# Whole fp32 matmuls, thirteen held tables and two row buffers in a DLRM tower kernel

### What does this kernel compute?

```python
def reference(r_dense_features, ids, tbl_0, ..., W_top1, b_top1, W_top2, b_top2, W_top3):
    e = jnp.stack([tbl_0[ids[:, 0]], ..., tbl_25[ids[:, 25]]], axis=1)        # 2048 x 26 x 128
    combined = jnp.concatenate([r_dense_features[:, None, :], e], axis=1)     # 2048 x 27 x 128
    z = jnp.einsum('bfd,bgd->bfg', combined, combined)[:, iu, ju]             # 351 pairs, i < j
    h = jnp.concatenate([z, r_dense_features], axis=1)                        # 2048 x 479
    h = jnp.maximum(h @ W_top1 + b_top1, 0.0)                                 # 512
    h = jnp.maximum(h @ W_top2 + b_top2, 0.0)                                 # 256
    return h @ W_top3                                                         # 1
```

### Which lines change?

The held tables, the pairs, the dense features and layer 1's weights are no longer split into fp32r parts: each product is one matmul of fp32 operands, and the rounding copies, the subtractions and their tiles go. Thirteen tables are held instead of twelve, so 13 are gathered, in groups of 4, 3, 4 and 3 features (one of them the dense features). There are two buffers of rows and two of grams, one for each tile of a turn, and five one-hot buffers in place of four. GpSimd waits only for the transposes of the rows that it overwrites. ScalarE copies both halves of every gram; VectorE only compares. The cut diff:

```diff
-NUM_HOT = 12
+NUM_HOT = 13
-    SLOTS = 4
-    AHEAD = 4
+    SLOTS = 5
-    GROUPS = [list(range(g, min(g + 4, NR))) for g in range(0, NR, 4)]
+    ENDS = (0, 4, 7, 11, NR)
+    GROUPS = [list(range(a, b)) for a, b in zip(ENDS, ENDS[1:])]
-    HOT = [[f, f + 1] for f in range(0, NH - 2, 2)] + [[NH - 2], [NH - 1]]
+    HOT = [list(range(f, min(f + 2, NH))) for f in range(0, NH, 2)]
-    STEPS = (TILE0[:7] + [("round_pairs",)] + TILE0[7:] + [("layer", "1a"), ("gram", 0)] + TILE1[:1]
+    STEPS = (TILE0 + [("layer", "1a"), ("gram", 0)] + TILE1[:1]
...
-        rows = sb("rows", [P, NR, D])
+        rows = [sb(f"rows{t}", [P, NR, D]) for t in range(2)]
-        dense_hi = sb("dense_hi", [D, SB], fp32r)
-        dense_lo = sb("dense_lo", [D, SB], fp32r)
-        gram = sb("gram", [P, NJ * P])
+        dense_sb = sb("dense_sb", [D, SB])
+        gram = [sb(f"gram{t}", [P, NJ * P]) for t in range(2)]
-        hot_hi = sb("hot_hi", [P, NH, HC, D], fp32r)
-        onehot = [sb(f"onehot{n}", [P, HC, SB], fp32r) for n in range(SLOTS)]
+        held = sb("held", [P, NH, HC, D])
+        onehot = [sb(f"onehot{n}", [P, HC, SB]) for n in range(SLOTS)]
...
         def wait_rows_free(eng, s, t, g):
-            if t == 1:
-                wait_rows(eng, s, 0, g)
-            elif s > 0:
-                wait_rows(eng, s - 1, 1, g)
+            if s > 0:
+                wait_rows(eng, s - 1, t, g)
         def copy_gram(eng, copy, h, s, t, first):
-            if t == 1:
-                eng.wait_ge(pairs_in[0], MOVED * (s + 1))
-            elif not first:
-                eng.wait_ge(pairs_in[1], MOVED * s)
+            if not first:
+                eng.wait_ge(pairs_in[t], MOVED * s)
...
                         wait_rows_free(pool, s, t, g)
-                        if s > 0:
-                            wait_landed(s, t, g)
-                        if s > 0 and t == 0 and g == 1:
-                            pool.wait_ge(gram_done[1], 2 * s)
...
             dve.wait_ge(row_numbers, 1)
-            for f in range(SLOTS):
+            for f in range(NH):
                 compare(0, f, True)
-                rest(f)
-            turn(0, True, False)
-            with dve.Fori(1, TURNS - 1) as s:
-                turn(s, False, False)
-            turn(TURNS - 1, False, True)
-            rest_of_pairs(TURNS - 1)
+            with dve.Fori(1, TURNS) as s:
+                for f in range(NH):
+                    compare(s, f, False)
...
                     elif kind == "gram":
-                        copy_gram(act, copy, 0, s, *n, first)
+                        for h in range(2):
+                            copy_gram(act, copy, h, s, *n, first)
...
-                for m, f in enumerate(HOT[u]):
+                for f in HOT[u]:
                     pe.wait_ge(compared, NH * s + f + 1)
-                    for part in (hot_hi, hot_lo):
-                        if first:
-                            pe.wait_ge(hot_rounded if part is hot_hi else hot_split, f + 1)
-                        for c in range(HC):
-                            mm = nc.tensor.matmul(psum[:, bank, m * SB:(m + 1) * SB],
-                                                  part[0:HP_ROWS, f, c, :],
-                                                  onehot[f % SLOTS][0:HP_ROWS, c, :],
-                                                  start=(part is hot_hi and c == 0),
-                                                  stop=(part is hot_lo and c == HC - 1))
+                    if first:
+                        pe.wait_ge(held_in[f], 32)
+                    for c in range(HC):
+                        mm = nc.tensor.matmul(psum[:, bank, (f % 2) * SB:(f % 2 + 1) * SB],
+                                              held[0:HP_ROWS, f, c, :], onehot[f % SLOTS][0:HP_ROWS, c, :],
+                                              start=(c == 0), stop=(c == HC - 1))
                     mm.then_inc(hot_done, 1)
...
-                if n == 0:
-                    rows_in, x_hi, x_lo = D, dense_hi[:, :], dense_lo[:, :]
-                else:
-                    rows_in, x_hi, x_lo = FILL[z], pairs_hi[0:FILL[z], z, :], pairs_lo[0:FILL[z], z, :]
-                w_hi, w_lo = (w[0:rows_in, z, c * P:(c + 1) * P] for w in (w1_hi, w1_lo))
-                nc.tensor.matmul(o, w_hi, x_hi, start=(n == 0), stop=False)
-                nc.tensor.matmul(o, w_hi, x_lo, start=False, stop=False)
-                return nc.tensor.matmul(o, w_lo, x_hi, start=False, stop=(n == ZC))
+                rows_in, x = (D, dense_sb[:, :]) if n == 0 else (FILL[z], pairs[0:FILL[z], z, :])
+                return nc.tensor.matmul(o, w1_sb[0:rows_in, z, c * P:(c + 1) * P], x, start=(n == 0), stop=(n == ZC))
```

More of the change, by code:

```diff
@@ L3 @@
 from contextlib import ExitStack
-NUM_HOT = 12
+NUM_HOT = 13
 def dlrm_tower(nc, ids, dense, tables, ident, hot_ids, hot_tables, hot_rows, w1, b1, w2, b2, w3, out):
     fp32 = mybir.dt.float32
-    fp32r = mybir.dt.float32r
     i16 = mybir.dt.int16
@@ L36, in dlrm_tower @@
     ZC = len(FILL)
-    ZP = max(FILL)
     MOVED = 16 * len(PIECES)
     RELUS = C1 + C2
-    GROUPS = [list(range(g, min(g + 4, NR))) for g in range(0, NR, 4)]
+    ENDS = (0, 4, 7, 11, NR)
+    GROUPS = [list(range(a, b)) for a, b in zip(ENDS, ENDS[1:])]
     NG = len(GROUPS)
     IDS_A = SLOTS
-    HOT = [[f, f + 1] for f in range(0, NH - 2, 2)] + [[NH - 2], [NH - 1]]
+    HOT = [list(range(f, min(f + 2, NH))) for f in range(0, NH, 2)]
     assert NG == 4 and len(HOT) == 7 and C1 == 4 and C2 == 2
@@ L66, in sem @@
             return ctx.enter_context(nc.semaphore(name))
[L69 to L75, removed]
         idx = sb("idx", [P, TILES, NC], i32)
-        rows = sb("rows", [P, NR, D])
+        rows = [sb(f"rows{t}", [P, NR, D]) for t in range(2)]
         feats = sb("feats", [D, 2, P, NF])
-        dense_hi = sb("dense_hi", [D, SB], fp32r)
-        dense_lo = sb("dense_lo", [D, SB], fp32r)
-        gram = sb("gram", [P, NJ * P])
+        dense_sb = sb("dense_sb", [D, SB])
+        gram = [sb(f"gram{t}", [P, NJ * P]) for t in range(2)]
         pairs = sb("pairs", [P, ZC, SB])
-        pairs_lo = pairs[:, :, :].bitcast(fp32r)
-        pairs_hi = sb("pairs_hi", [P, ZC, SB], fp32r)
         h1 = sb("h1", [P, C1, SB])
@@ L90, in dlrm_tower @@
         ident_sb = sb("ident_sb", [P, P])
-        w1_hi = sb("w1_hi", [P, ZC + 1, N1], fp32r)
+        w1_sb = sb("w1_sb", [P, ZC + 1, N1])
         w2_sb = sb("w2_sb", [P, C1, N2])
@@ L95, in dlrm_tower @@
         b2_sb = sb("b2_sb", [P, C2])
-        hot_hi = sb("hot_hi", [P, NH, HC, D], fp32r)
-        onehot = [sb(f"onehot{n}", [P, HC, SB], fp32r) for n in range(SLOTS)]
+        held = sb("held", [P, NH, HC, D])
+        onehot = [sb(f"onehot{n}", [P, HC, SB]) for n in range(SLOTS)]
         hot_rows_sb = sb("hot_rows_sb", [P, HC])
         ids_b = sb("ids_b", [P, NH, SB], i16)
-        y = gram[64:65, 0:TURNS * SB]
+        y = gram[0][64:65, 0:TURNS * SB]
         psum = ctx.enter_context(nc.psum_tensor("psum", [P, 8, 512], fp32))
@@ L111, in dlrm_tower @@
         gathered = [[sem(f"gathered{t}_{g}") for g in range(NG)] for t in range(2)]
-        gathered_last = [[sem(f"gathered_last{t}_{g}") for g in range(NG)] for t in range(2)]
-        raw_in = [sem(f"raw_in{f}") for f in range(NH)]
+        held_in = [sem(f"held_in{f}") for f in range(NH)]
         ids_in = [sem(f"ids_in{n}") for n in range(2)]
@@ L117, in dlrm_tower @@
         weights_in = sem("weights_in")
[L118 to L127, removed]
+        w1_in = sem("w1_in")
+        dense_copied = sem("dense_copied")
         row_numbers = sem("row_numbers")
@@ L157, in wait_rows_free @@
         def wait_rows_free(eng, s, t, g):
-            if t == 1:
-                wait_rows(eng, s, 0, g)
-            elif s > 0:
-                wait_rows(eng, s - 1, 1, g)
-        def wait_gathered(eng, s, t, g):
-            eng.wait_ge(gathered[t][g], 16 * (sum(f > 0 for f in GROUPS[g]) - 1) * (s + 1))
-        def copy_gram(eng, copy, h, s, t, first):
-            dst = gram[0:NJ, :].rearrange("i (j q h k) -> i j q h k", j=NJ, q=4, h=2)
-            if t == 1:
-                eng.wait_ge(pairs_in[0], MOVED * (s + 1))
-            elif not first:
-                eng.wait_ge(pairs_in[1], MOVED * s)
+            if s > 0:
+                wait_rows(eng, s - 1, t, g)
+        def copy_gram(eng, copy, h, s, t, first):
+            dst = gram[t][0:NJ, :].rearrange("i (j q h k) -> i j q h k", j=NJ, q=4, h=2)
+            if not first:
+                eng.wait_ge(pairs_in[t], MOVED * s)
             eng.wait_ge(gram_done[h], 2 * s + t + 1)
@@ L183, in move_pairs @@
                 eng.dma_start(pairs[p0:p0 + n * w, c, t * P:(t + 1) * P],
-                              gram[0:n, (j0 - 1) * P:(j0 - 1 + w) * P].rearrange(
+                              gram[t][0:n, (j0 - 1) * P:(j0 - 1 + w) * P].rearrange(
                                   "i (j b) -> i j b", j=w)).then_inc(pairs_in[t], 16)
@@ L201, in load_dense @@
```

(98 more changed lines are left out.)

### What does the profiler show before the change?

One profiled execution on the slowest core, in us unless ns is written; L12 is line 12 of the kernel. 1 busy time (PEld: TensorE's weight loads), 2 busy tenths in 40 slices (PEclk: granted clock), 3 DMA queues, 4 the chain that ended last, 5 costly groups with the idle time before them and its releaser, 6 DMA issues.

```text
span 469.3 us, 14516 instructions
## 1 busy us (share of the span) xinstructions
PE 386.0 (82%) x6416; PEld 354.4 (76%) x6416; DVE 280.9 (60%) x190; ACT 159.6 (34%) x271; POOL 221.0 (47%) x228
## 2 busy tenths in 40 slices
PE   1886676898889898899989599798977799689937
PEld 1775576887779788798889598798867798579735
DVE  4999679627449186665786085674773466571210
ACT  2364521333213342226322242225411353134412
POOL 5777136552366426663356526564356523753000
PEclk9999889698879999599999799799998799869969
DMA  7996033111312113211231113211331103211000
GB/s 192 256 265 213 15 97 90 42 43 28 91 50 70 34 42 103 67 45 32 86 76 45 39 33 106 68 45 28 92 80 45 39 25 90 61 42 28 17 16 2
DMA packets 22607, 33.30 MB, mean 71 GB/s; under 512 B 6111, under 2 KB 14943, under 8 KB 22587
## 3 DMA queue, kind: packets, MB, share of 16 engines
q1 hardware_dynamic: 15234, 18.26, 13.8%
q0 software_dynamic: 7168, 14.69, 12.0%
q10 hardware_dynamic: 186, 0.09, 0.1%
HBM read 29.93 MB, written 0.01 MB: 64 GB/s over the span
## 4 chain that ended last, share of the span: by engine, by line
PE 55%; another core or an unknown queue 12%; issue 11%; DMA 8%; SPq 6%; ACT 3%; POOL 2%; DVE 1%; ACTq 0%; POOLq 0%; DVEq 0%
PE psum L478 28%; PE psum L504 9%; DMA lows<-table 5%; PE psum L493 5%; PE psum L561 4%; SPq L183 3%; PE psum L517 3%; PE psum L518 3%; PE psum L519 3%; POOL rows L272 2%; SPq L216 2%; ACT feats L356 2%; DMA rows<-table,idx 2%; DMA pairs<-gram 1%
## 5 line engine op out<-in xcount | busy, mean ns | idle before, releaser
L272 POOL DMA_INDIRECT rows<-table,idx x224 | 220.8, 986 | 206.8 <-issue 76.2
L297 DVE TENSOR_TENSOR onehot<-ids_b,psum 125x2048 fp32r<-125x2048 int16 x96 | 216.7, 2284 | 64.7 <-remote 36.9
L478 PE MATMUL psum<-onehot,hot_hi 125*128 125x256 f32 x768 | 126.0, 307 | 36.6 <-issue 22.2
L356 ACT ACTIVATE feats<-psum 128x512 f32<-128x512 f32 (+2 forms) x120 | 81.7, 708 | 200.9 <-remote 96.4
L478 PEld LDWEIGHTS psum<-onehot,hot_hi 125*128 125x128 f32 x768 | 110.4, 209 | 46.8 <-issue 43.4
L478 PE MATMUL psum<-onehot,hot_lo 125*128 125x256 f32 x768 | 120.2, 299 | 6.4 <-issue 5.5
L478 PEld LDWEIGHTS psum<-onehot,hot_lo 125*128 125x128 f32 x768 | 108.1, 206 | 8.9 <-issue 7.5
L280 DVE COPY gram<-psum 26x416 f32<-26x416 f32 x64 | 37.4, 584 | 93.0 <-PE psum L504 73.9
L504 PEld LDWEIGHTS psum<-feats 128*26 128x26 f32 x4096 | 44.2, 108 | 25.5 <-issue 21.2
L504 PE MATMUL psum<-feats 128*26 128x26 f32 x4096 | 48.3, 197 | 18.2 <-issue 13.1
L356 ACT ACTIVATE gram<-psum 26x416 f32<-26x416 f32 (+1 forms) x72 | 35.5, 493 | 38.4 <-DMA pairs<-gram 27.9
(11 more groups left out here) (24 smaller groups left out, 120.2 us busy)
## 6 DMA issues: line engine op xcount, KB each, us to landing
lows<-table SPq DMA_DIRECT2D x12, 448.0 KB
ids_b<-hot_ids SPq DMA_DIRECT2D x8, 512.0 KB
rows<-table,idx POOLq DMA_INDIRECT x224, 2.5
ids_b<-hot_ids SPq DMA_DIRECT2D x8, 256.0 KB
rows<-dense SPq DMA_DIRECT2D x16, 64.0 KB
lows<-w SPq DMA_DIRECT2D x1, 1024.0 KB
lows<-table SPq DMA_DIRECT2D x12, 52.0 KB
pairs<-gram SPq DMA_DIRECT2D x16, 39.0 KB
```

What stands on the lines that cost most here:

```text
L272: pool.indirect_dma_start(out=rows[:, f, :], out_offset=None, in_=tables[f - 1], in_offset=bass.IndirectOffsetOnAxis(ap=idx[:, 2 * s + t, ...
L297: nc.vector.tensor_tensor(onehot[f % SLOTS][0:HP_ROWS, :, :], ids_b[0:HP_ROWS, f:f + 1, :].to_broadcast([HP_ROWS, HC, SB]), psum[0:HP_ROWS ...
L356: return nc.scalar.activation(o, x, ACT.Copy)
L478: mm = nc.tensor.matmul(psum[:, bank, m * SB:(m + 1) * SB], part[0:HP_ROWS, f, c, :], onehot[f % SLOTS][0:HP_ROWS, c, :], start=(part is h ...
```

### How fast was the old version?

| | before |
|---|---|
| time, median of 3 | 469.98 us (467.68 to 471.37) |
| the profiled execution: time / span | 471.1 us / 469.3 us |
| mean granted TensorE clock | 0.905 |
| TensorE busy (PE) / weight loads (PEld) | 386.0 us (82%) / 354.4 us (76%) |
| VectorE / ScalarE / GpSimd busy | 280.9 us (60%) / 159.6 us (34%) / 221.0 us (47%) |
| TensorE matmul instructions | 6,416 |

### What did the forecast say?

The prediction took TensorE's work within a turn of 256 samples, with gaps, to bound the kernel. Seven turns of 66.7 us (467 us) plus an unchanged 90 us gave 557 us, range 540 to 578.

### Did it help?

New time over old: 1.420, so slower.

The kernel after the change takes 665.78 us (median; 662.37 to 667.76), the kernel before 468.86 us in the same runs: 1.420 times as long, with a 95% interval of 1.416 to 1.425. That is 197 us slower, where 88 were forecast.

What follows compares the result with a forecast made beforehand.

Steps and rivals of the forecast that it cites:

- The price of a whole product: Held-table products on TensorE: whole fp32 takes 0.444 us each, as in layer 2, against 0.24 for a high and low pair.
- TensorE would then set the turn with hardly a gap: After the change TensorE alone needs 66.7 us a turn against 54.3; compares and gathers stay far below that.
- a turn of 66.7 us without gaps: Turn of 256 samples after the change, summed from TensorE's work alone: 66.7 us, against 54.3 before.
- the prediction's seven turns: Seven turns of TensorE's work, from one layer 2 to the next, come to 467 us.
- gaps to be won back: TensorE's gaps within a turn: removed copies, subtractions, one gather and waits can win back only some 8 to 12 us.
- the rest, 90 us: First loads, first turn and tail, outside seven turns: 90 us, estimated unchanged.
- The rival of the prediction: Whole held-table products cost only 0.24 us: turn near 43 us, about 400 us in all; faster by over 1% got 0.03.
- the prediction's own terms: TensorE's turn: held tables 46.2 us, layer 1 7.1, layer 2 3.55, layer 3 0.95, grams 5.9, transposes 3.1.

### Why was the prediction right in direction and wrong in size?

The main cause of the measured 197 us is twofold: whole fp32 products cost TensorE more (0.43 us in place of 0.24), and the gathers, set free of their waits, hold TensorE up (a tile's grams take 14.3 us beside them in place of 2.95). By the spans of the profiled executions, 192.2 us are made up of three parts. Whole held products alone, in the kernel before, lengthened the span from 469.3 to 530.2 us: 60.9. The kernel after without the gathers behind the first turn has 580.1 us: 49.9 more, half of it in six turns (the thirteenth table, 3.5 us a turn) and half ahead of the first layer 2. The gathers of the later turns take it to 661.5: 81.4, the largest part. These executions were made at different times, in which the kernel before took 469 to 476 us in the median, so a part is good to some 5 us.

- **The price of a whole product was right.** From layer 2, which was whole fp32 before, the prediction took 0.444 us a product in place of 0.24 for a high and a low part. After the change 40 products of held tables take 17.3 us (294.39 to 311.65), 0.43 each. The Trainium skill, "FP8 and Floating Point Precision", section "TensorE Precision Notes", counts four passes for true fp32; the trace agrees roughly: 0.43 us against 0.12 for one rounded product is 3.6 times.
- **That TensorE would then set the turn with hardly a gap was right only as long as the waits stood.** With whole held products alone in the kernel before, 18.8 us of work more a turn (96 products at 0.196) lengthened the turn by only 7.5 us, from 54.0 to 61.5, and TensorE was busy in 60.85 of 60.96 us. The gaps of 11 us were filled.
- **The step that failed is that one in the kernel after: a turn of 66.7 us without gaps.** The turn became 77.0 us (six turns, 168.24 to 630.44); over the prediction's seven turns that is 72 of the 109 us that were missed. The work had been summed well: with no gathers behind the first turn it is 65.4 us. But the prediction counted the removed waits of GpSimd only as gaps to be won back and asked whether the gathers fit into the turn by their sum, 27 us in 53. It did not ask what the gathers would run beside. The old wait for the grams kept them away from the second grams; with it gone thirteen gathers start at once after the transposes, and 2.95 us of grams take 14.3. Six turns with 11.6 us more are 70 us. With one wait added, so that these gathers start after the grams, the kernel took 621.85 us instead of 665.8, and without the gathers behind the first turn 583.54.
- **That the rest, 90 us, would stay unchanged failed too, and makes the other 37 us.** Less seven turns of 77.0, 127 us are left. It is as long without the gathers behind the first turn (583.54 less seven turns of 65.4 is 126), so that run, too, lies above the range. The prediction set the longer products of the first turn against a shorter tail, without numbers. The first layer 2 starts at 168.24 us instead of 113.62, 54.6 us later, and nearly two turns lie before it. With whole held products alone in the kernel before it started at 128.49, and in the kernel after without the later gathers at 153.88. In the first turn both row buffers are free, so 26 gathers run in one row, and TensorE takes single products from 25 to 40 us; the second grams of that turn stretch over some 19 us. The tail from the seventh layer 2 was 31.9 us and is 31.1.
- **The rival of the prediction, whole products at 0.24 us and 400 us in all, did not come: they took 0.43.** A rival that mattered was missing, that the rest of the change costs time by itself: with the products back at two rounded ones the kernel after still takes 557.5 us, 1.173 times the kernel before. Its turn is 64.7 us, where the prediction's own terms give 45.5 at 0.24 a product (not the 43 that it states); the second grams take 14.3 us there too, and the held products have gaps beside gathers. That the measured 557.5 equals the forecast is chance.

What the gathers take from TensorE was not settled. While they run beside the second grams, TensorE takes 15 or 16 instructions (matmuls and weight loads) in 11 us, where it takes 512 in 3 us alone, and the profile names no engine, transfer or semaphore that it waits for; the matmuls that do run are as short as ever (0.18 to 0.23 us). Three things on record narrow it down.

First, it is no fetch of instructions from memory, as far as the profile records fetches. The Trainium skill, "Runtime: NRT & Kernel Launch", section "Instruction fetch mechanics", says that a sequencer fetches its instructions through a DMA queue of its own. The trace agrees that there are such queues. The page after has two, with their packets, MB and share:

```profile
q8 instruction: 12, 0.20, 0.1%
...
q14 instruction: 5, 0.04, 0.0%
```

But only two of these packets come after 190 us, and none from 240 to 400 us, where two second grams stretch.

Second, the stop goes by the count of TensorE's instructions rather than by time. In the kernel after, TensorE takes 121 to 123 instructions from the start of the thirteen gathers until its first gap over 0.3 us, in 8.0 us; with two rounded products in place of each whole one 120 to 122 in 8.0 us beside grams, and 142 to 144 in 9 us where ten gathers run beside held products; with the gathers held back until after the grams 141 to 154, in 14 to 16 us of whole products. Ten gathers beside whole products, 12.2 us with 121 instructions, leave no gap in the kernel after. (These are the turns from 200 us on.)

Third, TensorE's finished work reaches other engines late. Without the gathers behind the first turn, 119 of ScalarE's 120 copies start within 0.04 us of the end, by the profile, of the product or transpose that they wait for (or of ScalarE's work before). With the gathers held back until after the grams, 11 start more than 1 us late. In the kernel before it is 30, up to 8.7 us late, and TensorE's short held products come in pieces beside gathers there too, as from 290.99 to 299.63. So part of the gaps that the prediction hoped to win back stood beside the gathers themselves; the kernel before was not run without them. One such copy waits for a product that ended at 290.8:

```profile
299.30 1.34 ACT L356 ACTIVATE feats<-psum 128x512 f32<-128x512 f32 x2 [9.60 <-remote]
```

Which part of a gather does this (its issue on GpSimd, its descriptors or its scattered reads) stays open.

### What carries over to other kernels?

A wait that looks like a brake can be what keeps two engines apart: before it is taken out, look on the timeline for what the freed work will run beside, not only whether it fits by its sum. When TensorE idles on "issue" while short matmuls stream, look whether gathers are being issued at that time, and move them among long matmuls, in rows short enough that TensorE takes few instructions beside them (here about 120). Work added to an engine with gaps is worth less than its price, as long as the gaps' cause does not move with it: 18.8 us of products cost 7.5 us a turn.

### What did the runs show of the hardware?

- Thirteen gathers of 64 KB, one every 1.25 us, hold up TensorE on the same core. The 256 instructions of a tile's grams take 2.95 us without them and 14.3 us beside them; among held products of 0.43 us, 28 gathers a turn with pauses between their groups cost next to nothing in the kernel before (60.85 of 60.96 us busy), while thirteen gathers without a pause lengthened the turn by 5 us (70.4 against 65.4). Pauses are no remedy by themselves: put back in the kernel after, the same waits left turns of 73.7 us in the mean.
- In the steady turns a row of gathers holds TensorE up only after some 120 to 150 of its instructions, matmuls and weight loads, whether these take 8 us or 15; it runs freely again 2 to 3 us after the last gather's issue (259.87 against 256.60).
- The clock falls with the stall. From 248.27 to 259.87 us TensorE was busy for 1.8 of 11.6 us; from 259.87 to 262.58 its granted clock was 0.50, the lower of its two levels (1.2 GHz in place of 2.4), and layer 3's four instructions behind it took 1.88 us instead of 1.02. The granted clock of two turns was 0.91 and 0.93; without the gathers it was 1.00 in the stretch from 300 to 450 us.
